# An expert stage one level deeper, as straight code, and a last stage with one load per tile

## Chip, cores and metric

The kernel runs on one core of one Trainium2 chip. The metric is the device time of one execution in microseconds (us); the lower the better. Engines are named as in the profile: PE (TensorE, matmul), PEld (its weight load), DVE (VectorE), ACT (ScalarE), POOL (GpSimd), SP (SyncE).

## What is computed

The reference adds two layers to x (16 graphs of 512 nodes, 128 features): a graph attention layer, and then a feed-forward layer in which each of the 8192 tokens goes to 2 of 8 experts. Only the second is touched here.

```python
x = x + gnn(layernorm(x), adj, W, a)
x = x + ffn(layernorm(x), Wg, bg, W1, b1, W2, b2)
# ffn: E = 8 experts, K = 2, D = 128, H = 512
gate_scores = x @ Wg.T + bg
topk_scores, topk_idx = top_k(gate_scores, 2)
combine = sum(softmax(topk_scores) * one_hot(topk_idx))
for e in range(8):
    h = relu(x @ W1[e].T + b1[e])
    y = h @ W2[e].T + b2[e]
    out = out + combine[..., e:e+1] * y
```

## The kernel before

It is one program with an instruction stream for each engine, written out by hand; semaphores order the streams, and each engine takes its own stream strictly in order. There are three stages in time.

The attention stage (until about 425 us) goes over the 16 graphs. It also normalises, gates and routes the tokens, and scatters each token's row (as two fp16 halves, a token number in column D and the code of its first expert in column D + 1) into a buffer in DRAM, `expert_rows`, grouped by expert, once for each of its two experts.

The expert stage (430 to 737 us) goes over 71 blocks of 256 such rows (`BLOCKS`, `BLK`); a table `tab` says at which row a block starts and which expert it has. For each block:

- SP loads the rows into one of four buffers `xb` (`load_rows`, L408 to L413). It waits until the block four earlier has been transposed (`bt_ready`) and its indices made (`bidx_steps`).
- PE transposes them (L1323, 4 matmuls, `bt_ready`), ACT copies the result to `xt` (L625, `xt_ready`).
- PE makes the hidden layer, the "up" product (L1338, 12 matmuls of 256 columns, `up_ready`); ACT applies bias and relu into `h32` (L632, 4 activations, `hid_ready`).
- DVE makes the indices of the output rows (L1092, L1096) and splits `h32` into two fp16 parts `hp` (L1081 the cast, L1083 the rest, `split_steps`).
- PE makes the "down" product (L1347, 24 matmuls of 128 columns, `down_ready`); DVE adds the bias into one of four `ysb` (L1102, `y_ready`).
- POOL sends the 256 rows to `expert_out` in DRAM with two indirect DMAs (L515).

The order is a software pipeline, `steps` (L343). In step s PE does: transposes of block s + 2, up of s + 1, down of s (`layers`, L1315). ACT does: `xt` of s + 2, hidden of s + 1 (`hidden`, L620). DVE does: indices and split of s + 1, bias of s (`work`, L1085). `xt`, `h32`, `hp` and the PSUM banks of transposes, up and down are two deep (`B.p`), `xb`, `ysb` and `bidx` four (`B.q`). The first four steps and the last five are straight code; between them a hardware loop runs 8 times over a body of 8 steps, with block numbers in registers. The expert number of a block is read from `tab` into a register by `value_load`: on PE in front of up (L1333), kept for the down one step later; in the first step of each loop pass, and of the straight part behind it, also a second time for the down (L1329). `blocks` (L333) does the same for SP and POOL, with a loop over four blocks.

The last stage (737 us to the end) goes over 16 tiles of 512 tokens with four buffers `yin`. The two expert outputs of token t lie in rows t and 8192 + t of `expert_out`. SP loads them with two DMAs for a tile (`load_y`, L420), each once the buffer's last store has landed; ACT scales the first (L643), DVE scales the second and adds x (L1111) and then the first (L1117); ACT issues the store (L648).

Of the kernel before, what the change touches and what calls it, by code (L numbers as in the profile page):

```python
# [33 lines left out]
P = 128  # L34
NB = 16
N = 512
D = 128
# [17 lines left out]
STEPS = 8  # L55
# [11 lines left out]
def constants(np):  # L67
# [15 lines left out]
    put(C_TOK, np.arange(TILES)[None, :] * P + r[:, None])  # L83
# [6 lines left out]
class Batch:  # L90
# [54 lines left out]
def build(nc, x, adj, W, a, Wg, bg, W1, b1, W2, b2, const, out):  # L145
    with ExitStack() as ctx:
# [15 lines left out]
        def C(k, rows=P):  # L162
# [94 lines left out]
        hp = G[:, :, :, :, :].rearrange("p a h t n -> p (a h t n)")[:, 4 * NC * BLK:8 * NC * BLK] \  # L257
            .bitcast(FP16).rearrange("p (a q c n) -> p a q c n", a=2, q=2, c=NC)
# [3 lines left out]
        bk = sb("bk", [P, 2, BT])  # L262
        bidx = sb("bidx", [P, 4, BT], I32)
        yin = adji[:, :, :, :].rearrange("p a t n -> p (a t n)").bitcast(F32) \
            .rearrange("p (b k t d) -> p b k t d", b=4, k=2, d=D)
# [37 lines left out]
            bidx_steps back0 back1 back2 back3 ld_y0 ld_y1 ld_y2 ld_y3 first_ready second_ready final_ready stored0 stored1 stored2 stored3 pool_turns dve_turns pe_turns"""  # L303
# [11 lines left out]
        yd = ybuf.rearrange("(k t p) d -> p k t d", k=2, p=P)  # L315
# [17 lines left out]
        def blocks(eng, body):  # L333
            for k in range(4):
                body(Batch(k))
            with eng.Fori(0, BLOCKS // 4 - 1) as i:
                for k in range(4):
                    body(Batch(4 + k, i, 4))
            for k in range(BLOCKS // 4 * 4, BLOCKS):
                body(Batch(k))  # L340


        def steps(eng, body):  # L343
            def fixed(s, first):
                at = lambda k: Batch(s + k) if 0 <= s + k < BLOCKS else None
                at.first = first
                return at

            def looped(u, i):
                at = lambda k: Batch(2 + u + k, i, STEPS)  # L350
                at.first = u == 0
                return at
            for s in range(-2, 2):
                body(fixed(s, s == -2))
            with eng.Fori(0, (BLOCKS - 4) // STEPS) as i:
                for u in range(STEPS):
                    body(looped(u, i))
            rest = 2 + (BLOCKS - 4) // STEPS * STEPS
            for s in range(rest, BLOCKS):
                body(fixed(s, s == rest))  # L360
# [12 lines left out]
        def _(sp):  # L373
# [60 lines left out]
        def _(pool):  # L434
# [76 lines left out]
            def send(B):  # L511
                hold(pool, S["bidx_steps"], B.n * 2 + 2, S["pool_turns"])
                hold(pool, S["y_ready"], B.n + 1, S["pool_turns"])
                for t in range(BT):
                    pool.indirect_dma_start(  # L515
                        ybuf, bass.IndirectOffsetOnAxis(ap=bidx[:, B.q, t:t + 1], axis=0),
# [6 lines left out]
        def _(act):  # L523
# [96 lines left out]
            def hidden(at):  # L620
                X, U = at(2), at(1)
# [18 lines left out]
            def first(n, q, k):  # L640
                act.wait_ge(ld_y[k], q * 32 + 32)
                for j in range(NT):
                    act.activation(yin[:, k, 0, j, :], yin[:, k, 0, j, :], ACT.Copy,  # L643
                                   scale=PR[:, 0, bass.ds(n * NT + j, 1)]).then_inc(S["first_ready"], 1)

            def store(n, k):
                act.wait_ge(S["final_ready"], n + 1)
                act.dma_start(outd[:, bass.ds(n * NT, NT), :], yin[:, k, 1]).then_inc(stored[k], 16)  # L648
# [12 lines left out]
        def _(dve):  # L661
# [716 lines left out]
```

## Time and profile before

| what | value |
|---|---|
| runs of the kernel | 794.29, 798.22, 799.16 us; median 798.22 us |
| the profiled execution | 790.41 us, its span 788.6 us |
| mean granted clock of TensorE over the span | 0.869 |
| busy share of the span | PE 68%, DVE 71%, ACT 57%, POOL 55% |

The span runs from the first to the last instruction; the 1.8 us between it and the execution's time lie around it. The profiled execution is an execution of its own, 1% under the median of the runs. A granted clock of 1.00 is TensorE at 2.4 GHz, 0.50 is 1.2 GHz.

### The profile page before, as it was taken

To read this page: it belongs to the slowest core of one execution; us is meant where nothing else is said; L and a number is where in the kernel's file an instruction comes from. 1 tells how busy PE (TensorE), PEld (TensorE's weight loads), DVE (VectorE), ACT (ScalarE), POOL (GpSimd) and SP (SyncE) were. 2 spreads that over 40 slices of the span, in tenths; PEclk is the share of its full clock that TensorE was granted. 3 is DMA by queue.
4 is the path that set the end of the run, shared out by engine and by line. 5 is a ranking of instruction groups with operands and counts; after the bars stand their busy time and mean duration, and the time that the engine had idled before them with its cause. 6 is when DMAs were issued, how large, how long until landed. Compare 5 with 4: busy or idle time off the path is not lost.

```text
span 788.6 us, 24973 instructions
## 1 busy us (share of the span) xinstructions
PE 537.5 (68%) x7570; PEld 464.6 (59%) x7571; DVE 558.8 (71%) x1645; ACT 450.7 (57%) x917; POOL 434.8 (55%) x404
## 2 busy tenths in 40 slices
PE   0548988888888788887511777777777877777100
PEld 0437887777777677776510666666666666666100
DVE  3748999889999998987660566665666656656355
ACT  0448987776677667765110666566665666555233
POOL 0014448888888888888774255554555545445100
PEclk9956999899889889998655999999999999989555
DMA  7902212232212222200134222222222222211498
GB/s 261 329 0 70 95 57 70 81 83 76 79 37 75 77 77 80 81 28 29 36 76 87 52 61 62 67 61 58 65 63 65 64 56 67 64 51 30 136 265 237
DMA packets 70470, 67.18 MB, mean 85 GB/s; under 512 B 7379, under 2 KB 54142, under 8 KB 70417
## 3 DMA queue, kind: packets, MB, share of 16 engines
q1 hardware_dynamic: 52064, 44.31, 19.6%
q0 software_dynamic: 8816, 17.46, 6.8%
q10 hardware_dynamic: 9536, 4.73, 2.2%
q8 instruction: 30, 0.49, 0.3%
q14 instruction: 24, 0.19, 0.1%
HBM read 44.16 MB, written 23.22 MB: 85 GB/s over the span
## 4 chain that ended last, share of the span: by engine, by line
DVE 28%; PE 23%; issue 20%; ACT 9%; DMA 7%; POOL 6%; another core or an unknown queue 2%; ACTq 2%; DVEq 1%; SPq 1%; POOLq 0%
PE bank L1338 9%; PE bank L1347 7%; ACT G L632 5%; DVE G L1083 4%; POOL expert_rows L467 4%; DVE G L1081 3%; DMA adji<-expert_out 3%; DVE bs L733 2%; DMA out<-adji 2%; DMA G<-in_L_ffn_W 2%; PE bank L1177 2%; DVE G L756 2%; DVE mv L736 1%; DVE T L765 1%
## 5 line engine op out<-in xcount | busy, mean ns | idle before, releaser
L515 POOL DMA_INDIRECT expert_out<-ysb,bidx x142 | 153.8, 1083 | 155.9 <-DVE ysb L1102 109.6
L632 ACT ACTIVATE G<-bank,b1s,sc 128x256 f32<-128x256 f32 x284 | 137.5, 564 | 75.2 <-PE bank L1338 68.0
L467 POOL DMA_INDIRECT expert_rows<-rowt,idx x128 | 146.0, 1141 | 49.1 <-issue 31.2
L540 ACT ACTIVATE G<-bank,s2c 128x512 uint8<-128x512 f32 x256 | 154.7, 697 | 10.2 <-PE bank L1154 10.2
L1177 PE MATMUL bank<-V,G 128*128 128x66 bf16 x3072 | 142.4, 203 | 11.0 <-issue 10.9
L1177 PEld LDWEIGHTS bank<-V,G 128*128 128x128 fp8e4 x3072 | 129.8, 103 | 23.2 <-issue 16.3
L1347 PE MATMUL bank<-W2h,G 128*128 x1704 | 109.1, 221 | 35.8 <-DVE G L1083 34.1
L1338 PE MATMUL bank<-xt,W1h 128*128 128x256 f16 x852 | 107.8, 277 | 32.1 <-issue 21.0
L1347 PEld LDWEIGHTS bank<-W2h,G 128*128 128x128 f16 x1704 | 99.3, 99 | 50.9 <-issue 50.3
L1081 DVE CAST G<-G 128x1024 f16<-128x1024 f32 x71 | 50.5, 711 | 105.4 <-ACT G L632 97.9
L1338 PEld LDWEIGHTS bank<-xt,W1h 128*128 x852 | 78.0, 99 | 53.7 <-issue 43.6
L1083 DVE TENSOR_TENSOR G<-G 128x1024 f16<-128x1024 f32 x71 | 87.0, 1225 | 2.4
L625 ACT ACTIVATE xt<-bank 128x512 f16<-128x512 f16 x71 | 42.5, 598 | 69.2 <-PE bank L1323 47.2
L1168 PE MATMUL bank<-V,edge 128*128 128x132 bf16 x768 | 67.7, 234 | 20.4 <-issue 15.7
L1168 PEld LDWEIGHTS bank<-V,edge 128*128 128x128 fp8e4 x768 | 53.5, 102 | 27.5 <-issue 27.2
L545 ACT ACTIVATE xn<-xr,nb,rs 128x128 f32<-128x128 f32 (+1 forms) x128 | 51.2, 478 | 15.5 <-DVE nb L742 15.4
L1323 PE MATMUL bank<-identh,xb 128*128 128x128 f16 x284 | 28.3, 223 | 28.0 <-DMA xb<-expert_rows 27.0
L442 POOL TENSOR_TENSOR rs<-rs,cst 128x4 f32<-128x4 f32 x32 | 41.6, 1299 | 6.3 <-POOL rs L439 6.3
L439 POOL TENSOR_SCALAR rs<-mv 128x4 f32<-128x4 f32 x32 | 19.0, 595 | 45.5 <-DVE mv L736 43.3
L457 POOL TENSOR_TENSOR V<-V 128x1056 f32<-128x1056 f32 x16 | 31.2, 1950 | 20.0 <-DVE V L870 20.0
L643 ACT ACTIVATE adji<-adji,PR 128x128 f32<-128x128 f32 x64 | 20.4, 390 | 37.1 <-DMA adji<-expert_out 37.1
L756 DVE TENSOR_TENSOR G<-G,edge 128x2048 uint16<-128x2048 uint16 x32 | 38.8, 1212 | 1.0 <-ACT G L540 1.0
(162 smaller groups left out, 870.5 us busy)
## 6 DMA issues: line engine op xcount, KB each, us to landing
adji<-in_adj SPq DMA_DIRECT2D x16, 1024.0 KB
xb<-expert_rows SPq DMA_DIRECT2D x71, 130.0 KB
adji<-expert_out SPq DMA_DIRECT2D x32, 256.0 KB, 4.2
out<-adji ACTq DMA_DIRECT2D x16, 256.0 KB, 2.9
expert_out<-ysb,bidx POOLq DMA_INDIRECT x142
G<-in_L_ffn_W SPq DMA_DIRECT2D x1, 2048.0 KB, 15.0
expert_rows<-rowt,idx POOLq DMA_INDIRECT x128
xr<-in_x SPq DMA_DIRECT2D x1, 768.0 KB, 11.5
```

What stands on the lines that cost most here:

```text
L467: pool.indirect_dma_start(xs, bass.IndirectOffsetOnAxis(ap=idx[:, Z.p, k, j:j + 1], axis=0), rowt[:, Z.p, j, :], None).then_inc(scattered[ ...
L515: pool.indirect_dma_start(ybuf, bass.IndirectOffsetOnAxis(ap=bidx[:, B.q, t:t + 1], axis=0), ysb[:, B.q, t, :], None, bounds_check=2 * TOK ...
L540: act.activation(Gs[:, M.p, h // 2, mt, :, h % 2], zb[h][:, :], ACT.Sign, bias=s2c[:, M.p, mt, h:h + 1]).then_inc(S["z_used"], 1)
L545: act.activation(dst[:, j, :], src[:, j, :], ACT.Identity, bias=nb[:, j:j + 1], scale=rs[:, j:j + 1]).then_inc(ready, 1)
L632: act.activation(h32[:, U.p, c, :], Up[U.p][c // 2][:, (c % 2) * BLK:(c % 2 + 1) * BLK], ACT.Relu, bias=b1s[:, bass.ds(ex * NC + c, 1)], s ...
L756: dve.tensor_tensor(w, w, edge[:, M.p].rearrange("p t n -> p (t n)"), ALU.bitwise_and) \
L1081: c.did(dve.tensor_copy(hp[:, U.p, 0], h32[:, U.p]))
L1083: c.did(dve.tensor_tensor(hp[:, U.p, 1], h32[:, U.p], hp[:, U.p, 0], ALU.subtract))
L1168: mm(o[:, :, HD + 1:VW], edge8[:, R.p, mt, nt * P:(nt + 1) * P], v[:, :, HD + 1:VW], start=(mt == 0 and q == 0), stop=False, skip_group_ch ...
L1177: last = mm(o[:, h, :], G8[:, R.p, h // 2, mt, nt * P:(nt + 1) * P, h % 2], v[:, h, :], start=False, stop=(part == H and mt == NT - 1 and ...
L1338: last = mm(o, w, xt[:, U.p, xq, :], start=(n == 0), stop=(n == 2))
L1347: last = mm(Yp[Y.p][:, t, :], hp[:, Y.p, hq, c, t * P:(t + 1) * P], w[wq], start=(c == 0 and n == 0 and t == 0), stop=(c == NC - 1 and n = ...
```

## The change

1. `steps` runs from step -3, and in step s PE does the transposes of block s + 3, up of s + 2 and down of s; ACT `xt` of s + 3 and hidden of s + 2; DVE indices and split of s + 2 and the bias of s.
2. `hp` gets four buffers instead of two (in the same tile `G`, whose space was free in this stage), `bidx` eight instead of four. The two DVE instructions for the indices become one, and its semaphore counts one a block.
3. The loops of `steps` and `blocks` are written out for all blocks.
4. PE reads the expert number of block s + 3 between up and down, and keeps it for the up one step later and the down three steps later.
5. The two outputs of token t lie in rows 2t and 2t + 1 of `expert_out`, so that one DMA loads a tile's outputs, 1024 bytes in a piece in place of 512.

```diff
-    put(C_TOK, np.arange(TILES)[None, :] * P + r[:, None])
+    put(C_TOK, 2 * (np.arange(TILES)[None, :] * P + r[:, None]))
...
-        self.p, self.q = base % 2, base % 4
+        self.p, self.q, self.o = base % 2, base % 4, base % 8
...
-        hp = G[:, :, :, :, :].rearrange("p a h t n -> p (a h t n)")[:, 4 * NC * BLK:8 * NC * BLK] \
-            .bitcast(FP16).rearrange("p (a q c n) -> p a q c n", a=2, q=2, c=NC)
+        hp = G[:, :, :, :, :].rearrange("p a h t n -> p (a h t n)")[:, 4 * NC * BLK:12 * NC * BLK] \
+            .bitcast(FP16).rearrange("p (a q c n) -> p a q c n", a=4, q=2, c=NC)
...
-        bk = sb("bk", [P, 2, BT])
-        bidx = sb("bidx", [P, 4, BT], I32)
+        bidx = sb("bidx", [P, 8, BT], I32)
...
-            .rearrange("p (b k t d) -> p b k t d", b=4, k=2, d=D)
+            .rearrange("p (b t k d) -> p b t k d", b=4, k=2, d=D)
...
-        yd = ybuf.rearrange("(k t p) d -> p k t d", k=2, p=P)
+        yd = ybuf.rearrange("(t p k) d -> p t k d", k=2, p=P)
...
         def blocks(eng, body):
-            for k in range(4):
-                body(Batch(k))
-            with eng.Fori(0, BLOCKS // 4 - 1) as i:
-                for k in range(4):
-                    body(Batch(4 + k, i, 4))
-            for k in range(BLOCKS // 4 * 4, BLOCKS):
-                body(Batch(k))
+            for n in range(BLOCKS):
+                body(Batch(n))
...
         def steps(eng, body):
...
+            for s in range(-3, BLOCKS):
+                body(lambda k, s=s: Batch(s + k) if 0 <= s + k < BLOCKS else None)
...
                 ge(sp, S["bt_ready"], B.n - 3)
-                ge(sp, S["bidx_steps"], B.n * 2 - 6)
+                ge(sp, S["bidx_ready"], B.n - 3)
...
-                for c in range(2):
-                    sp.dma_start(yin[:, k, c], yd[:, c, bass.ds(n * NT, NT), :]).then_inc(ld_y[k], 16)
+                sp.dma_start(yin[:, k], yd[:, bass.ds(n * NT, NT), :, :]).then_inc(ld_y[k], 16)
...
-                hold(pool, S["bidx_steps"], B.n * 2 + 2, S["pool_turns"])
+                hold(pool, S["bidx_ready"], B.n + 1, S["pool_turns"])
...
             def hidden(at):
-                X, U = at(2), at(1)
+                X, U = at(3), at(2)
...
-                ge(dve, S["down_ready"], U.n - 1)
+                ge(dve, S["down_ready"], U.n - 3)
                 c = Chain(dve, S["split_steps"], 2, U.n)
-                c.did(dve.tensor_copy(hp[:, U.p, 0], h32[:, U.p]))
+                c.did(dve.tensor_copy(hp[:, U.q, 0], h32[:, U.p]))
                 c.wait()
-                c.did(dve.tensor_tensor(hp[:, U.p, 1], h32[:, U.p], hp[:, U.p, 0], ALU.subtract))
+                c.did(dve.tensor_tensor(hp[:, U.q, 1], h32[:, U.p], hp[:, U.q, 0], ALU.subtract))
...
-                X, U, Y = at(2), at(1), at(0)
+                U, Y = at(2), at(0)
                 if U:
                     dve.wait_ge(ld_rows[U.q], U.f * 16 + 16)
-                    ge(dve, back[U.q], U.f * 16 * BT)
-                    c = Chain(dve, S["bidx_steps"], 2, U.n)
-                    c.did(dve.tensor_scalar(bk[:, U.p, :], xb[:, U.q, :, D + 1], tf[:, 5, bass.ds(U.n, 1)],
-                                            float(TOK), ALU.not_equal, ALU.mult))
-                if U:
-                    c.wait()
-                    c.did(dve.tensor_tensor(bidx[:, U.q, :], bk[:, U.p, :], xb[:, U.q, :, D], ALU.add))
+                    ge(dve, back[U.q], (U.f - 1) * 16 * BT)
+                    dve.scalar_tensor_tensor(bidx[:, U.o, :], xb[:, U.q, :, D + 1], tf[:, 5, bass.ds(U.n, 1)],
+                                             xb[:, U.q, :, D], ALU.not_equal, ALU.add).then_inc(S["bidx_ready"], 1)
                     split(U)
...
-            held = {}
+            held = [None, None, None]
+
+            def expert(B):
+                return pe.value_load(tab[0:1, 1, bass.ds(B.n, 1)], min_val=0, max_val=E - 1)
 
             def layers(at):
-                X, U, Y = at(2), at(1), at(0)
+
+                X, U, Y = at(3), at(2), at(0)
                 if X:
...
-                if Y:
-
-                    ey = held.pop("e", None)
-                    if ey is None or at.first:
-                        ey = pe.value_load(tab[0:1, 1, bass.ds(Y.n, 1)], min_val=0, max_val=E - 1)
+                ey, ex = held[0], held[2]
                 if U:
                     pe.wait_ge(S["xt_ready"], U.n + 1)
                     ge(pe, S["hid_ready"], (U.n - 1) * NC)
-                    ex = held["e"] = pe.value_load(tab[0:1, 1, bass.ds(U.n, 1)], min_val=0, max_val=E - 1)
...
+                held[:] = held[1:] + [expert(X) if X else None]
                 if Y:
                     pe.wait_ge(S["split_steps"], Y.n * 2 + 2)
                     ge(pe, S["y_ready"], Y.n - 1)
...
-                                last = mm(Yp[Y.p][:, t, :], hp[:, Y.p, hq, c, t * P:(t + 1) * P], w[wq],
+                                last = mm(Yp[Y.p][:, t, :], hp[:, Y.q, hq, c, t * P:(t + 1) * P], w[wq],
```

What is left out adapts the last stage's instructions to the new order inside `yin` (the same instructions on as many elements) and the semaphore's name.

## Rows read from the trace of the kernel before

**Rows 1.** Windows: us, busy PE, PEld, DVE, ACT, POOL, PEclk, DMA share
```profile
440.58:722.73 282.15, 219.21 (x2717) 183.44 (x2717) 177.81 (x339) 170.03 (x340) 146.37 (x135) 0.99 0.22 61
444.73:477.99 33.26, 25.60 (x321) 21.22 (x321) 21.32 (x41) 20.64 (x41) 17.64 (x16) 1.00 0.24 65
477.99:510.99 33.00, 25.52 (x320) 21.33 (x321) 21.05 (x41) 20.07 (x40) 17.62 (x17) 1.00 0.23 62
736.87:788.60 51.73, 0.00 (x0) 0.00 (x0) 28.79 (x80) 20.43 (x64) 0.00 (x0) 0.50 0.83 243
```
**Rows 2.** Waits, 467 to 700 us: engine, line <- releaser: total us, times, longest
```profile
DVE G L1081 <- ACT G L632: 73.1, 48, 4.9
...
PE bank L1347 <- DVE G L1083: 25.1, 39, 1.8
```
**Rows 3.** Timeline, loop: start, us, what [idle before <-releaser]; DVE, then PE
```profile
485.75 0.69 DVE L1081 CAST G<-G 128x1024 f16<-128x1024 f32 x1 [2.06 <-ACT G L632]
486.48 1.23 DVE L1083 TENSOR_TENSOR G<-G 128x1024 f16<-128x1024 f32 x1
...
487.84 1.50 PE L1347 MATMUL bank<-W2h,G 128*128 x24 [1.22 <-DVE G L1083]
...
489.91 1.23 DVE L1083 TENSOR_TENSOR G<-G 128x1024 f16<-128x1024 f32 x1
...
489.84 1.48 PE L1338 MATMUL bank<-xt,W1h 128*128 128x256 f16 x12 [0.28 <-issue]
491.27 1.50 PE L1347 MATMUL bank<-W2h,G 128*128 x24
...
493.41 1.48 PE L1338 MATMUL bank<-xt,W1h 128*128 128x256 f16 x12 [0.41 <-issue]
```
**Rows 4.** Timeline of PE, end of the loop and the straight part behind it
```profile
703.22 0.39 PE L1323 MATMUL bank<-identh,xb 128*128 128x128 f16 x4
703.51 1.48 PE L1338 MATMUL bank<-xt,W1h 128*128 128x256 f16 x12
...
712.27 1.48 PE L1338 MATMUL bank<-xt,W1h 128*128 128x256 f16 x12 [1.04 <-issue]
713.59 1.50 PE L1347 MATMUL bank<-W2h,G 128*128 x24
714.93 0.39 PE L1323 MATMUL bank<-identh,xb 128*128 128x128 f16 x4
715.49 0.72 PE L1338 MATMUL bank<-xt,W1h 128*128 128x256 f16 x5 [0.18 <-issue]
```
**Rows 5.** Source of L1333 on PE: duration ns min/median/max
```profile
L1333 PEldq TENSOR_LOAD <-tab x71: 297/303/492, 431.6 to 722.0; - x71
```
**Rows 6.** Timeline of POOL's sends in the loop
```profile
485.54 1.03 POOL L515 DMA_INDIRECT expert_out<-ysb,bidx  x1 [0.30 <-issue]
...
490.30 1.69 POOL L515 DMA_INDIRECT expert_out<-ysb,bidx  x1 [0.30 <-issue]
492.42 0.98 POOL L515 DMA_INDIRECT expert_out<-ysb,bidx  x1 [0.43 <-issue]
```
**Rows 7.** Timeline at the stage's start: third xt on ACT, third up on PE
```profile
436.41 0.59 ACT L625 ACTIVATE xt<-bank 128x512 f16<-128x512 f16 x1
...
440.59 1.48 PE L1338 MATMUL bank<-xt,W1h 128*128 128x256 f16 x12 [0.23 <-issue]
```
**Rows 8.** DMA queues: instruction packets, 444.73 to 477.99 and 430 to 737 us
```profile
q8 instruction: 3, 0.05, 0.6%
...
q8 instruction: 6, 0.10, 0.1%
```
**Rows 9.** Timeline of ACT: the stage's longest wait in its middle
```profile
692.78 1.93 ACT L632 ACTIVATE G<-bank,b1s,sc 128x256 f32<-128x256 f32 x4 [3.13 <-remote]
```
**Rows 10.** DMA queue q1, 742 to 786 us; then 30 to 40 us
```profile
q1 hardware_dynamic: 14829, 7.36, 57.5%
...
q1 hardware_dynamic: 1280, 2.59, 70.4%
```

More of the change, by code:

```diff
@@ L54 @@
 TAB = BLOCKS + 1
-STEPS = 8
 XS_ROWS = E * CAP + BLK
@@ L302, in build @@
             ld_rows0 ld_rows1 ld_rows2 ld_rows3 bt_ready xt_ready up_ready hid_ready split_steps down_ready y_ready
-            bidx_steps back0 back1 back2 back3 ld_y0 ld_y1 ld_y2 ld_y3 first_ready second_ready final_ready stored0 stored1 stored2 stored3 pool_turns dve_turns pe_turns"""
+            bidx_ready back0 back1 back2 back3 ld_y0 ld_y1 ld_y2 ld_y3 first_ready second_ready final_ready stored0 stored1 stored2 stored3 pool_turns dve_turns pe_turns"""
         S = {n: sem(n) for n in names.split()}
@@ L333, in blocks @@
         def blocks(eng, body):
-            for k in range(4):
-                body(Batch(k))
-            with eng.Fori(0, BLOCKS // 4 - 1) as i:
-                for k in range(4):
-                    body(Batch(4 + k, i, 4))
-            for k in range(BLOCKS // 4 * 4, BLOCKS):
-                body(Batch(k))
-        def steps(eng, body):
[L344 to L360, printed above, removed]
+            for n in range(BLOCKS):
+                body(Batch(n))
+        def steps(eng, body):
+            for s in range(-3, BLOCKS):
+                body(lambda k, s=s: Batch(s + k) if 0 <= s + k < BLOCKS else None)
         def pad_rows(eng, experts):
@@ L515, in send @@
                     pool.indirect_dma_start(
-                        ybuf, bass.IndirectOffsetOnAxis(ap=bidx[:, B.q, t:t + 1], axis=0),
+                        ybuf, bass.IndirectOffsetOnAxis(ap=bidx[:, B.o, t:t + 1], axis=0),
                         ysb[:, B.q, t, :], None, bounds_check=2 * TOK - 1, oob_is_err=False) \
@@ L640, in first @@
             def first(n, q, k):
-                act.wait_ge(ld_y[k], q * 32 + 32)
+                act.wait_ge(ld_y[k], q * 16 + 16)
                 for j in range(NT):
-                    act.activation(yin[:, k, 0, j, :], yin[:, k, 0, j, :], ACT.Copy,
+                    act.activation(yin[:, k, j, 0, :], yin[:, k, j, 0, :], ACT.Copy,
                                    scale=PR[:, 0, bass.ds(n * NT + j, 1)]).then_inc(S["first_ready"], 1)
@@ L647, in store @@
                 act.wait_ge(S["final_ready"], n + 1)
-                act.dma_start(outd[:, bass.ds(n * NT, NT), :], yin[:, k, 1]).then_inc(stored[k], 16)
+                act.dma_start(outd[:, bass.ds(n * NT, NT), :], yin[:, k, :, 1, :]).then_inc(stored[k], 16)
             for k in range(4):
@@ L1108, in second @@
             def second(n, q, k):
-                dve.wait_ge(ld_y[k], q * 32 + 32)
+                dve.wait_ge(ld_y[k], q * 16 + 16)
                 for j in range(NT):
-                    dve.scalar_tensor_tensor(yin[:, k, 1, j, :], yin[:, k, 1, j, :], PR[:, 1, bass.ds(n * NT + j, 1)],
+                    dve.scalar_tensor_tensor(yin[:, k, j, 1, :], yin[:, k, j, 1, :], PR[:, 1, bass.ds(n * NT + j, 1)],
                                              xr[:, bass.ds(n * NT + j, 1), :].rearrange("p a d -> p (a d)"),
@@ L1115, in second @@
                 dve.wait_ge(S["second_ready"], n * NT + NT)
-                yk = yin[:, k].rearrange("p c t d -> p c (t d)")
-                dve.tensor_tensor(yk[:, 1], yk[:, 1], yk[:, 0], ALU.add).then_inc(S["final_ready"], 1)
+                yk = yin[:, k]
+                dve.tensor_tensor(yk[:, :, 1, :], yk[:, :, 1, :], yk[:, :, 0, :], ALU.add).then_inc(S["final_ready"], 1)
             with dve.Fori(0, 4) as q:
```

## Prediction

> **What bounds the kernel now.** I read the page first and then, for the stage that the change touches, windows, waits and timeline. Between the third up (440.58) and the last (722.73) lie 68 steps in 282.15 us, 4.149 a step. Per step PE is busy 219.21/68 = 3.22, DVE 2.61, ACT 2.50, POOL 2.15 [rows 1]: no engine is full, so a loop of waits sets the pace. The waits name it: the cast of the split waits for ACT's relu (73.1 us in all), and 39 times of 56 PE's down waits for the split's second part (25.1 us) [rows 2]. The timeline shows one turn: cast 485.75, rest 486.48 to 487.71, down 487.84 after 1.22 us of idle PE. Where the split came early, down follows up at once: up 489.84, down 491.27, next up 493.41, a step of 3.57 [rows 3]. So the loop of waits is up, relu, split, down of one block, with only one other up and one other down to fill it. The last stage takes 51.73 us with a DMA share of 0.83 and next to idle engines [rows 1]: DMA bounds it.
>
> **The change part by part.** *One level deeper.* Down of s now waits for a split made two steps back instead of one. The way from an up to its down is about 5.9 us (from that step: 1.4 us of up until ACT can begin, up to 0.6 more until it does, relu 1.9, then 485.75 to 487.84 for the split); the old order gave it one step and 1.4 us, the new one two steps and 1.4 us, which suffices down to a step of 2.3. The 25.1 us of waits go, and what is late next is PE itself. Its step has four bounds. From below: down 1.34 (713.59 to the transposes at 714.93), transposes to up 0.29 with no gap where PE lagged behind its instruction stream (703.22 to 703.51), up 1.32 (712.27 to 713.59): 2.95 [rows 4]. From above: 3.57, the loop's unhindered step [rows 3]. Between: the straight-code step 712.27 to 715.49, 3.22, in which down did not wait and 0.18 idle stood before up [rows 4]; and PE's busy time, 3.22. I take 3.2, next to the two rows that agree. 68 x (4.149 - 3.2) = 64.5 us.
>
> *The expert number* (a load of 0.303 us, 71 times [rows 5]) moves from ahead of up to ahead of down. Queued behind it are the 24 downs, then everything of the next step. Its cover is the up in PE's queue (1.32 us); with the cover gone it costs its 0.30 to about 0.4, the idle before up in rows 3. That is what parts 2.95 from 3.57, so it is in the range already.
>
> *Straight code.* The first step of a loop pass loads two expert numbers (1.04 idle before up instead of 0.18 [rows 4]); this goes, and is part of 4.149 against 3.2. On the other side code must be fetched: the first pass, with 3 instruction packets in it, took 33.26 us, the second, with none, 33.00 [rows 1, 8]. 0.26 for 8 steps, over some 65 steps that were repeats before: 2.1 us lost. Bounds: 0 and the rival below.
>
> *One index instruction for two* (and no wait between them), eight index buffers: DVE waits 73.1/48 = 1.5 us for the relu [rows 2], so the 0.4 saved are worth 0; were DVE the bound they would be worth 0.4 a step. Four index buffers would have held the deeper DVE back until the scatter of two blocks before had landed; eight keep that wait away. Four `hp` buffers cost nothing, they lie in free space. SP's loads hang on the same two events as before, three steps ahead of their transposes; PE's idle ahead of those is not among the waits of rows 2, and I cost this at 0. Of the bound engines behind PE, ACT has 2.50 and DVE 2.61 busy in 3.2: room for 0.6 of gaps.
>
> *POOL* sends twice a block: 0.43 + 0.98 + 0.30 + 0.98 = 2.69 at its quickest, and a send can take 1.69, 0.71 more [rows 6]. With one such stretch a step it is 3.40, with two 4.11. On average a send took 146.37/135 = 1.08 [rows 1], so 2.90. It fits in 3.2. The send at 490.30 began inside the split's second part (489.91 to 491.14) and was long; the one at 485.54 had the whole cast (485.75 to 486.44) inside it and took 1.03, and the cast its usual 0.69 [rows 3, 6]. So a send seems to be held at its beginning only.
> The Trainium skill, page "SBUF — State Buffer", section "Who interferes with whom", says more: VectorE and GpSimd share one pair of ports as an exclusive lock, and whoever comes second is blocked for the whole instruction, a cast by name. The overlap at 485.54 speaks against it for the cast; a rival below follows it through.
>
> *Start of the stage.* The third up waited for the first down; now it needs only its `xt`, ready at 436.41 + 0.59 = 437.0, so up at 437.2 in place of 440.59 [rows 7]: 3.4 us. At the end the way from the last up to the end of the stage (14 us) stays.
>
> *Rows 2t and 2t + 1.* The scatter sends as many pieces of the same size: 0; no row shows neighbouring rows, I take no effect either way beyond 1 us. *One load per tile.* 32 loads of 256 KB in 512-byte packets are 16384 packets. In the last stage a packet of q1 takes 0.575 x 44 x 16 / 14829 = 27.3 ns; at the kernel's start, with 2048-byte packets, 0.704 x 10 x 16 / 1280 = 88 ns [rows 10]. On the straight line between them 1024 bytes take 47.5 ns. Loads before: 16384 x 27.3 / 16 = 28.0 us of all 16 engines; after: 8192 x 47.5 / 16 = 24.3. As DMA bounds the stage I count the 3.7 us in full. Bounds: 0 (54.6 ns, or packets not joined) and 14 (27.3 ns).
>
> **Sum.** Against the profiled execution, 790.4 (span 788.6 and 1.8 around it): 790.4 - 64.5 + 2.1 - 3.4 - 3.7 = 720.9. The runs had a median of 798.2, 7.8 above it; the same 69.5 off gives 728.7, and as the result is a median of runs I forecast **729 us**. With 3.57 for the step: 68 x 0.579 = 39.4, and no gain at the end, 757.5. With 2.95 and 3.7: 81.5 + 3.4 + 3.7 - 2.1 = 86.5, 711.7; with 14 at the end another 10 less, which I give half. The forecast's own range is 706 to 758.
>
> **Rivals.** *POOL and DVE take turns.* If every send and both parts of the split excluded one another, a step would take at least 2 x 0.98 + 0.69 + 1.23 = 3.88. Gain 68 x 0.269 + 3.4 + 3.7 - 2.1 = 23.3: 775 us. For it: the 1.69 [rows 6]. Against: the overlap at 485.54, and mean sends of 1.08. This is the rule of the Trainium skill's page "SBUF — State Buffer" made into a mechanism.
> *Code loading, the other side.* Straight code of 74 steps needs an instruction packet about every third step: the pass with 3 packets had 8 steps, so 27 more than the 6 of before [rows 8]. If each stopped PE as long as ACT once waited in mid-stage, 3.13 us [rows 9], that is 84.5 us: 798.2 - 71.6 + 84.5 = 811 us, slower. It decides from 71.6/27 = 2.65 us a packet. Against it: 0.26 for three packets [rows 1], and no packet near 692.
> *The change doesn't do what it says.* Another two-deep buffer (`y_ready` ahead of down: the bias of a block stands behind the split of two blocks later on DVE) takes the split's place, the step stays near 4.1, and the loads stay in 512-byte packets. Only the start and loop passes are gained: 68 x 0.05 + 3.4 - 2.1 = 4.7: 793 us. Against it: in a 3.2 step, counted from its transposes, up begins at 0.6, its split ends 5.9 later, the bias 0.5 after that, at 7.0; the down that needs its bank comes at 2 x 3.2 + 0.6 + 1.3 = 8.3.
>
> **Chances.** Forecast 0.79, taking turns 0.11, no effect 0.05, code loading 0.05. Differences under 1% cannot be told from none. Faster by over 1%: 0.79 + 0.11 = 0.90; same 0.05; slower 0.05. The range, 704 to 764, leaves out those three rivals' middles and little else.
>
> **What would show it.** Right: steps of 3.2 in the windows, PE busy over 90% at clock 1.00; down no longer waiting for the split; instruction packets through the whole stage without idle PE beside them; stage end near 737 - 66 = 671; a last stage of 48 us with some 8200 load packets. Wrong: POOL without idle and sends of 1.7 (taking turns); idle PE "issue" at each packet (code loading); PE waiting for DVE's bias ahead of down (no effect).

## The result, and the profile after

The changed kernel took 773.69 us (median of 10 runs, 769.81 to 785.46), the kernel before beside it 798.48 us (789.77 to 805.09): ratio 0.9725, 95% interval 0.9675 to 0.9774. It is 25 us faster where 69.5 were forecast; 729 us, and the range up to 764, were missed. Ratios here and below are of fast executions alone, while an execution over 1.5% above the fastest of its kernel stays in the medians and ranges (785.46 here, and four of the ten of `straight_only` below, at 825.58 to 854.42 us). The profiled execution of after took 775.67 us, its span 773.8.

Windows of after (columns as in [rows 1]): from the third up to the last, and the last stage.

```profile
443.92:704.36 260.44, 226.79 (x2720) 194.16 (x2718) 170.06 (x273) 167.97 (x343) 150.51 (x131) 0.94 0.25 67
...
723.82:773.80 49.98, 0.00 (x0) 0.00 (x0) 29.08 (x80) 20.43 (x64) 0.00 (x0) 0.50 0.82 252
```

The 68 steps that took 4.149 us each now take 260.44/68 = 3.830, not 3.2. PE's granted clock, 0.99 in [rows 1], is 0.94. The waits of after, 444 to 704 us, answer to [rows 2]:

```profile
ACT xt L602 <- remote: 79.3, 19, 6.8
...
DVE ysb L1075 <- remote: 40.0, 18, 4.6
...
PE bank L1320 <- issue: 23.7, 48, 1.1
...
PE bank L1310 <- issue: 8.9, 22, 0.5
```

Down (L1320) no longer waits for the split. In its place PE waits for nothing that the profile shows ("issue"), in the middle of its own products, and ACT and DVE wait at the same times, up to 6.8 us, for a releaser that the profile doesn't name. The timeline of after shows what such a stretch looks like (compare [rows 3, 4]):

```profile
465.91 1.47 PE L1310 MATMUL bank<-xt,W1h 128*128 128x256 f16 x12
...
466.36 1.13 POOL L492 DMA_INDIRECT expert_out<-ysb,bidx  x1 [1.72 <-DVE ysb L1075]
...
467.22 1.50 PE L1320 MATMUL bank<-W2h,G 128*128 x24
467.80 0.98 POOL L492 DMA_INDIRECT expert_out<-ysb,bidx  x1 [0.30 <-issue]
...
468.78 1.38 PE L1310 MATMUL bank<-xt,W1h 128*128 128x256 f16 x9
...
469.18 1.19 POOL L492 DMA_INDIRECT expert_out<-ysb,bidx  x1 [0.40 <-issue]
...
470.60 0.38 PE L1310 MATMUL bank<-xt,W1h 128*128 128x256 f16 x2 [0.43 <-issue]
...
470.68 0.98 POOL L492 DMA_INDIRECT expert_out<-ysb,bidx  x1 [0.30 <-issue]
...
471.34 0.28 PE L1310 MATMUL bank<-xt,W1h 128*128 128x256 f16 x1 [0.37 <-issue]
...
472.05 1.50 PE L1320 MATMUL bank<-W2h,G 128*128 x24 [0.42 <-issue]
472.28 0.60 ACT L602 ACTIVATE xt<-bank 128x512 f16<-128x512 f16 x1 [3.49 <-remote]
472.33 0.48 DVE L1075 SCALAR_TENSOR_TENSOR ysb<-bank,sc,b2b 128x256 f32<-128x256 f32 x1 [1.55 <-remote]
```

The first step, 465.91 to 468.78, takes 2.87: better than forecast. Then nine matmuls of up run, and the last three come in pieces, at 470.60 and 471.34, the down at 472.05: 0.7 us apart. The next up is late by some 4 us. Read along PE, it is a stall without a cause; beside it POOL has sent four times, 1.4 to 1.5 us apart. That the two belong together had to be shown. SP, which issues the row loads, has a trace of it as well: register instructions that mostly take 0.037 and 0.029 us took up to 0.69 (its line L390; count, then min/median/max ns). In the kernel before, with as many sends, they already took up to 0.70.

```profile
L390 SPq FUSED_REGOPS  x71: 3/37/693, 435.1 to 695.6; - x71
L390 SPq MOVE xb<-expert_rows x71: 3/29/684, 435.2 to 695.7; - x71
```

### The profile page after: what moved, and what is told of

It is laid out like the page before. It is cut to its first block, busy times and chain, and to the rows that moved or that the text cites. A ratio compares the mean times of both kernels' runs of the same rounds, so it can differ in the third digit from the quotient of the medians.

```text
span 773.8 us, 23649 instructions
## 1 busy us (share of the span) xinstructions
PE 542.8 (70%) x7570; PEld 474.8 (61%) x7570; DVE 543.7 (70%) x1573; ACT 446.8 (58%) x916; POOL 442.4 (57%) x404
## 4 chain that ended last, share of the span: by engine, by line
PE 37%; DVE 21%; issue 19%; DMA 8%; POOL 5%; ACT 4%; another core or an unknown queue 3%; DVEq 1%; SPq 1%; POOLq 0%; ACTq 0%
PE bank L1320 14%; PE bank L1310 13%; POOL expert_rows L444 3%; DMA adji<-expert_out 3%; PE bank L1150 3%; DVE bs L710 3%; PE bank L1300 2%; DMA G<-in_L_ffn_W 2%; DMA out<-adji 2%; DVE G L733 2%; PE bank L1141 2%; DVE mv L713 1%; ACT G L517 1%; DVE T L742 1%
## 5 line engine op out<-in xcount | busy, mean ns | idle before, releaser
L492 POOL DMA_INDIRECT expert_out<-ysb,bidx x142 | 161.9, 1140 | 127.7 <-DVE ysb L1075 75.1
L444 POOL DMA_INDIRECT expert_rows<-rowt,idx x128 | 145.7, 1138 | 47.5 <-issue 31.9
L1150 PE MATMUL bank<-V,G 128*128 128x66 bf16 x3072 | 140.3, 201 | 10.0 <-issue 9.4
L1150 PEld LDWEIGHTS bank<-V,G 128*128 128x128 fp8e4 x3072 | 127.6, 102 | 21.9 <-issue 14.3
L1320 PE MATMUL bank<-W2h,G 128*128 x1704 | 120.5, 227 | 28.2 <-issue 26.1
L1320 PEld LDWEIGHTS bank<-W2h,G 128*128 128x128 f16 x1704 | 105.8, 102 | 45.5 <-issue 44.3
L1310 PE MATMUL bank<-xt,W1h 128*128 128x256 f16 x852 | 117.9, 286 | 9.3 <-issue 8.9
L1310 PEld LDWEIGHTS bank<-xt,W1h 128*128 x852 | 84.1, 103 | 26.6 <-issue 15.0
L1058 DVE CAST G<-G 128x1024 f16<-128x1024 f32 x71 | 52.9, 745 | 54.8 <-ACT G L609 52.2
L1075 DVE SCALAR_TENSOR_TENSOR ysb<-bank,sc,b2b 128x256 f32<-128x256 f32 x71 | 34.1, 480 | 44.9 <-remote 43.1
L1300 PE MATMUL bank<-identh,xb 128*128 128x128 f16 x284 | 30.3, 235 | 26.9 <-DMA xb<-expert_rows 26.9
```

What stands on the lines that cost most here:

```text
L444: pool.indirect_dma_start(xs, bass.IndirectOffsetOnAxis(ap=idx[:, Z.p, k, j:j + 1], axis=0), rowt[:, Z.p, j, :], None).then_inc(scattered[ ...
L492: pool.indirect_dma_start(ybuf, bass.IndirectOffsetOnAxis(ap=bidx[:, B.o, t:t + 1], axis=0), ysb[:, B.q, t, :], None, bounds_check=2 * TOK ...
L1058: c.did(dve.tensor_copy(hp[:, U.q, 0], h32[:, U.p]))
L1150: last = mm(o[:, h, :], G8[:, R.p, h // 2, mt, nt * P:(nt + 1) * P, h % 2], v[:, h, :], start=False, stop=(part == H and mt == NT - 1 and ...
L1300: last = pe.transpose(XTp[X.p][:, q, t * P:(t + 1) * P], xv[:, t, q, :], identh[:, :])
L1310: last = mm(o, w, xt[:, U.p, xq, :], start=(n == 0), stop=(n == 2))
```

## The experiments

Where a table or text gives a step, it is the time from the start of the third up to that of the last, over 68, in that kernel's profiled execution, as for 4.149.

**Is it straight code? Is it the number of PE's instructions?** Three theories came first: A, PE can't take so many instructions for long; B, straight code must be fetched; C, the density of PE's own columns; with D, the forecast's rival of POOL and DVE taking turns. Loops back, the deeper pipeline kept:

```diff
-            for s in range(-3, BLOCKS):
+            for s in range(-3, 8):
...
+            with eng.Fori(0, 7) as i:
+                for u in range(8):
+                    body(looped(u, i))
+            for s in range(64, BLOCKS):
...
+                if at.first:
+                    held[:] = [expert(at(k)) for k in range(3)]
```

> The changed kernel with the expert stage's loops as hardware loops again (eight blocks a pass), all else as changed. Between its first and last up the changed kernel takes 265 us, in which PE stands still in the middle of a product for 48 us in all, in some 20 places. Theory A (issue rate: PE takes no more than some 28 of its instructions in a us for long, a step has some 105 of them, so 3.75 us): the stalls stay, first to last up 265 to 272 us, time within 1% of the changed kernel, 766 to 781 us. Rival B (straight code: the stalls are waits for instructions fetched anew): the stalls go, some 220 us from first to last up, time some 730 us. Rival D (POOL and DVE take turns): as A.

Measured 790.75 us (783.04 to 796.31), ratio to before 0.981 [0.967, 0.996]. From 510 to 690 us its DMA queues list no instruction packet at all (the two lines are all queues there), and yet PE stalls within an up, in pieces 0.7 us apart:

```profile
q1 hardware_dynamic: 11923, 5.84, 13.7%
q0 software_dynamic: 2816, 5.55, 9.1%
```

```profile
626.59 1.13 PE L1331 MATMUL bank<-xt,W1h 128*128 128x256 f16 x7
628.20 0.27 PE L1331 MATMUL bank<-xt,W1h 128*128 128x256 f16 x1 [0.48 <-issue]
628.93 0.38 PE L1331 MATMUL bank<-xt,W1h 128*128 128x256 f16 x2 [0.46 <-issue]
629.70 0.27 PE L1331 MATMUL bank<-xt,W1h 128*128 128x256 f16 x1 [0.39 <-issue]
```

So B is out as the cause of the stalls. But A expected 766 to 781 us, and this is above it: a step of 276.22/68 = 4.062 where the changed kernel has 3.830. By the ratios, 0.981 and 0.9725, whose intervals overlap, the two can't be told apart. Straight code seems to be worth something, which neither theory had; runs further down bear that out. The other half, loops written out in the kernel before:

```diff
+            for s in range(-2, BLOCKS):
+                body(fixed(s, s == -2))
```

> The kernel before with its expert stage's loops written out, no deeper pipeline. Theory A: it issues some 26 PE instructions in a us, below the rate; at most three stalls, first to last up 285 to 292 us, time within 1% of before, some 790 to 805 us. Rival B: as many steps of straight code, so some 20 stalls of 2.4 us; those that PE's idle time doesn't take up make it slower, 805 to 845 us. Rival D: as A.

Measured 800.94 us, ratio 0.991 [0.987, 0.996], and a step of 281.53/68 = 4.140. Without the deeper pipeline straight code gives about 1%, and costs nothing that the ratio shows. Then the same columns in fewer and in more PE instructions, after with 12 downs and before with 24 ups:

```diff
-                            for t in range(BT):
-                                last = mm(Yp[Y.p][:, t, :], hp[:, Y.q, hq, c, t * P:(t + 1) * P], w[wq],
+                            last = mm(Yp[Y.p].rearrange("p t d -> p (t d)"), w[wq], hp[:, Y.q, hq, c, :],
```

> The changed kernel with the down product as 12 matmuls of 256 columns (the block of W2 as weights, the tokens moving) in place of 24 of 128, so the expert outputs come out transposed within a block: the same columns, 24 PE instructions fewer in a step (81 in place of 105). Theory A: 81 at 28 in a us are 2.9 us, under the step that the products take by themselves, so the stalls go but for a few; step 3.0 to 3.1, time 720 to 735 us. Rival B: a fifth fewer instruction bytes, a fifth fewer stalls: some 763 us. Rival C (the columns that PE streams are what it is throttled for): unchanged, 766 to 781 us. Rival D: unchanged too.

```diff
-                            last = mm(o, w, xt[:, U.p, xq, :], start=(n == 0), stop=(n == 2))
+                            for t in range(BT):
+                                last = mm(o[:, t * P:(t + 1) * P], w, xt[:, U.p, xq, t * P:(t + 1) * P],
```

> The kernel before (looped) with the up product as 24 matmuls of 128 columns in place of 12 of 256: the same columns, 24 PE instructions more in a step, some 130. Theory A: 130 at 28 in a us are 4.6 us a step in place of 4.15, so 71 x 0.45 = 32 us more, some 830 us, with stalls in the middle of products as in the changed kernel. Rivals B, C and D: no stalls, the time of before but for what more weight loads cost PE itself, 798 to 806 us.

Both went against theory A. With fewer instructions the changed kernel stalled all the same and was no faster, 793.2 us (785.36 to 801.15), ratio 0.986 [0.969, 1.002], step 4.064, above what any of the four theories expected; with 24 more a step the kernel before stayed at 799.0 us, ratio 0.997 [0.991, 1.002], without such stalls, as B, C and D expected. Windows of the two:

```profile
440.71:717.07 276.36, 230.57 (x1903) 183.28 (x1901) 168.25 (x271) 168.01 (x343) 154.53 (x131) 0.90 0.23 63
```

```profile
442.85:727.35 284.50, 219.75 (x3533) 198.45 (x3533) 177.48 (x339) 169.75 (x340) 147.91 (x135) 1.00 0.22 61
```

3533 matmuls in 284.5 us went through without stalls in mid-product, 1903 in 276.4 did not. What the kernels that stall share is that between the stalls POOL's sends lie closer together, two in each step of 2.8 to 3.6 us; over the whole window, stalls included, their number is nearly that of before (131 in 276.4 us and 135 in 282.15). That became theory F.

**Is it the sends?** Once fewer, once more of them:

```diff
-                for t in range(BT):
+                for t in range(1):
                     pool.indirect_dma_start(
```

> The changed kernel with one indirect DMA a block in place of two: the second half of each block's rows isn't sent, and so that nothing unsent is read, the last stage loads its tiles from x (two loads a tile). The issue rate, straight code and PE's columns have each failed one run; new theory F: POOL's indirect sends, when they follow one another closely, hold up the instruction streams of other engines, PE's above all. Between first and last up the changed kernel sent one each 1.87 us and had 20 stalls. Theory F: the stalls go (under 5 us in the middle of products in place of 48), steps of 2.9 to 3.1 throughout, 205 to 222 us from first to last up in place of 265, time some 720 to 735 us. Rival C (PE is held for the density of its own columns): as many stalls or more, 260 to 270 us. Rival H (the row loads, one a step, hold it up): as rival C.

```diff
+                if B.p:
+                    pool.indirect_dma_start(
+                        spare, bass.IndirectOffsetOnAxis(ap=bidx[:, B.q, 0:1], axis=0),
+                        ysb[:, B.q, 0, :], None, bounds_check=2 * TOK - 1, oob_is_err=False) \
```

> The kernel before with a third send in every second block (its first 128 rows once more, to a spare buffer): 177 sends in place of 142, POOL 3.4 us of sends in a step on average, under the step of 4.15. Theory F: at the 1.87 to 1.98 us a send that the changed kernels with stalls came to, 177 sends need 330 to 350 us from first to last up in place of 290, with stalls in the middle of products, which the kernel before doesn't have; time some 835 to 860 us. Rivals C and H: PE and the loads do what they did before; no stalls, at most 10 us more for POOL's longer block, 798 to 810 us.

Half the sends: 714.28 us (711.22 to 717.9), ratio 0.898 [0.889, 0.908]. 35 sends more in the kernel before: 885.54 us (875.39 to 896.36), ratio 1.109 [1.086, 1.131], which is 2.5 us for each added send. Windows of the two, third up to last:

```profile
444.63:650.30 205.67, 204.22 (x2720) 181.53 (x2717) 166.48 (x273) 172.47 (x343) 88.96 (x66) 1.00 0.25 66
```

```profile
444.22:812.66 368.44, 251.17 (x2716) 203.35 (x2717) 180.24 (x339) 169.66 (x340) 181.26 (x169) 0.90 0.19 53
```

With half the sends PE is busy 204.22 of 205.67 us at a granted clock of 1.00, a step of 3.025; so C is out too: PE can be as dense as that. H, the row loads, is out with it: they still come one a step, and faster. Of the 54.8 us between this window and that of after, 260.44 - 226.79 - (205.67 - 204.22) = 32.2 are idle PE; the other 22.6 are PE's longer busy time on the same 2720 matmuls, at a mean granted clock of 0.94 in place of 1.00. With more sends POOL is busy for half of the 368 us only, and everything is late. F was confirmed in direction; `half_sends` came out 6 us below its 720 to 735, `more_sends` 25 us above its 835 to 860.

**What of a send?** Half its rows, half its bytes, no indices:

```diff
-                        ysb[:, B.q, t, :], None, bounds_check=2 * TOK - 1, oob_is_err=False) \
+                        ysb[0:64, B.q, t, :], None, bounds_check=2 * TOK - 1, oob_is_err=False) \
```

> The changed kernel with both sends, each of 64 rows in place of 128 (half of each block's rows isn't sent; the last stage loads from x). Same number of send instructions, half the descriptors and bytes. Theory F1 (what a send is made of, its descriptors or bytes, does it): the stalls shrink to less than half, first to last up 205 to 235 us. Theory F2 (each send instruction does it): as the changed kernel, 258 to 270 us.

```diff
-                        ysb[:, B.q, t, :], None, bounds_check=2 * TOK - 1, oob_is_err=False) \
+                        ysb[:, B.q, t, 0:D // 2], None, bounds_check=2 * TOK - 1, oob_is_err=False) \
```

> The changed kernel with both sends of 128 rows, but 64 of the 128 columns (256 bytes a row in place of 512, to a buffer of its own; the last stage loads from x). Same sends and descriptors, half the bytes. If bytes written do it, the stalls shrink to less than half, first to last up 205 to 235 us; if descriptors or the instruction do it, as the changed kernel, 258 to 270 us.

```diff
-                    pool.indirect_dma_start(
...
+                    pool.dma_start(ylin[bass.ds(B.n * BLK + t * P, P), :], ysb[:, B.q, t, :]).then_inc(back[B.q], 16)
```

> The changed kernel with each send as a plain DMA of the same 128 rows, issued by POOL as before but to consecutive rows of a buffer of its own, so without indices (the last stage loads from x). Theory F3 (the indirect instruction does it): no stalls, 205 to 225 us from first to last up. Theory F4 (any DMA that POOL issues does it): stalls as in the changed kernel, 255 to 275 us.

Each of these three ran once. Half the rows, 786.44 us, and half the bytes, 775.84, changed nothing for the better (269.20 and 263.88 us for the 68 steps, after 260.44). Plain DMAs of the same rows by the same engine: 707.37 us, and the window is that of half the sends:

```profile
439.29:644.93 205.64, 204.22 (x2720) 181.52 (x2718) 166.69 (x273) 172.88 (x343) 94.77 (x133) 1.00 0.32 88
```

They go through the same software queue with as many packets (the page's third part, `direct_sends`, then after):

```profile
q0 software_dynamic: 8816, 18.37, 7.7%
```

```profile
q0 software_dynamic: 8816, 17.46, 7.1%
```

So it is neither the packets on the queue nor the data: it goes with the indirect instruction, whatever it carries. Two things changed along with the indices: the plain DMAs write consecutive rows, and each keeps POOL busy for 0.54 us in the median in place of 0.98. Plain DMAs to scattered rows weren't tried, but half as many scattered rows changed nothing. And POOL's time in a send isn't what stalls PE: in `half_sends` a send takes 1.34 us in the median, longer than in after, and PE doesn't wait.

```profile
L493 POOL DMA_INDIRECT expert_out<-ysb,bidx x71: 977/1344/1978, 451.4 to 659.2; - x71
```

Is it slow itself, or does it only hold up others? 64 of them with nothing beside them:

```diff
             blocks(pool, send)
+            for m in range(64):
+                pool.indirect_dma_start(
+                    spare[m // 8], bass.IndirectOffsetOnAxis(ap=bidx[:, (m % 8 // 2 + 7) % 8, m % 2:m % 2 + 1], axis=0),
```

> The changed kernel with 64 more indirect sends of 128 rows, to spare buffers, behind the last block and ahead of the last stage, where PE, ACT and DVE have nothing to do. It measures what a send costs when it is all there is. Theory F5 (POOL can send every 1.28 us, 0.98 and 0.30 between, for as long as one likes, and what closely spaced sends hold up is other engines): 82 to 90 us more, 64 times 1.28 and a landing. Theory F6 (sends are served one each 1.9 to 2.1 us, and a backlog holds up everything): 120 to 137 us more, with sends of 1.6 to 1.8 us.

852.7 us in its one run, 79 more than the changed kernel, just under F5's 82 to 90: each took 0.98, one every 1.28 (from 717.8 to 798.7). A send alone isn't slow; F6 is out.

```profile
L500 POOL DMA_INDIRECT spare<-ysb,bidx x64: 978/978/982, 717.8 to 798.7; - x64
```

**Was the kernel before held up too, and what is straight code worth?** The last question needs the sends out of the way. Each of these three has the edit of `half_sends`, on the kernel before, on the deeper looped one and on the straight one of before:

> The kernel before with one send a block in place of two (half of each block's rows isn't sent; the last stage loads from x). Theory F (sends that follow one another closely hold up PE's instruction stream): before sends one each 2.04 us and has one stall in the stage, at its end; the loop of waits sets its pace, so it stays, 283 to 290 us from first to last up, time 788 to 802 us. Rival F' (the sends already hold the kernel before): as the changed kernel with half the sends, far under that, below 260 us from first to last up.

> The changed kernel with its expert stage in hardware loops and one send a block (half of each block's rows isn't sent; the last stage loads from x): with the sends out of the way it tells what the straight code is worth. The straight kernel with half the sends took 211.0 us from first to last up. If straight code saves the loop's own cost: 217 to 228 us (three expert numbers read at the start of each of seven passes, some 1 us each, and waits against registers), 720 to 735 us in all. If straight code costs fetching: 205 to 211 us, some 710 us.

> The kernel before with its expert stage's loops written out and one send a block (half of each block's rows isn't sent; the last stage loads from x); no deeper pipeline. The same kernel with loops took 268.7 us from first to last up. If straight code is worth what it was in the deeper pipeline (248.4 to 211.0): 230 to 250 us. If it is worth only what it was with all sends (290.0 to 289.5): 265 to 269 us.

They took 766.0 us (ratio 0.964 [0.958, 0.970]), 751.15 (0.942 [0.937, 0.946]) and, one run, 739.21. The first expectation missed: the kernel before gains 30 us, 21.5 of them in the 68 steps, though nothing stalled in its products; from first to last up it takes 268.7 us, between the 283 of F and the 260 of F'. The second took 248.4 us there, more than the 217 to 228 expected, the third 243.2, inside its 230 to 250. The steps of all eight, in us:

| pipeline, code | two sends a block | one send |
|---|---|---|
| before, loops | 4.149 | 260.68/68 = 3.834 |
| before, straight | 4.140 | 235.24/68 = 3.459 |
| deeper, loops | 276.22/68 = 4.062 | 244.04/68 = 3.589 |
| deeper, straight (the change) | 3.830 | 3.025 |

The second send costs 0.32, 0.68, 0.47 and 0.81 a step: the faster a pipeline is without it, the more. With one send the straight code is worth 0.38 and 0.56 a step, 25 and 38 us over 68 steps; with two it is worth 0.01 and 0.23. More than half of the loop's price in `looped_half_sends` stands ahead of the first up of a pass: the step that leads to it takes 5.1 to 6.0 us, eight times (seven passes and the straight part behind them), in all some 21 of the 38 us over the straight code's 3.025. The other steps take mostly 3.2 to 3.6. One pass begins so, with the clock lower behind its idle time (a mean of 0.75 from 585.8 to 592.6, 1.00 from there to 598):

```profile
588.04 2.56 PE L1332 MATMUL bank<-xt,W1h 128*128 128x256 f16 x12 [2.24 <-issue]
...
592.58 1.47 PE L1332 MATMUL bank<-xt,W1h 128*128 128x256 f16 x12
...
595.45 1.47 PE L1332 MATMUL bank<-xt,W1h 128*128 128x256 f16 x12
```

Where the sends held up the kernel before without a stall is seen in its waits: ACT's relu waited 56.8 us for the up that PE had made, and with one send 24.8 (467 to 700 us, before and `before_half_sends`):

```profile
ACT G L632 <- PE bank L1338: 56.8, 44, 1.8
```

```profile
ACT G L632 <- PE bank L1338: 24.8, 49, 1.3
```

**Is closeness enough?** The attention stage sends eight times a graph, six of them with only one addition of POOL's between the first two and the other four, and PE stands still there in the same kind of pieces in both kernels. Its sends spread over POOL's other work, in two ways:

```diff
                 if p2:
                     rstd1(p2)
+                if m4:
+                    scatter(m4, 1)
...
                 if m2:
                     rstd2(m2)
                 if m4:
-                    scatter(m4, 1)
+                    scatter(m4, 2)
```

> The changed kernel with POOL's eight scatters of the attention stage spread over a graph: where two, then two, then four of them stood together, each pair stands between two of POOL's other jobs, which come later for it. The same number of sends. Theory F, by closeness: the stall of some 2.1 us of idle PE that each graph has in the middle of PE's sums goes or halves, the attention stage ends 12 to 30 us earlier, time 744 to 762 us. If only the rate over a long time counts, or if POOL's later jobs hold up more than the stalls did: within 1% of the changed kernel or slower, 766 to 790 us.

```diff
                     scatter(m4, 2)
-                    scatter(m4, 3)
                 if m1:
                     add(m1, 1)
+                if m4:
+                    scatter(m4, 3)
```

> The changed kernel with the last two of a graph's eight scatters in the attention stage behind POOL's second addition, so that no more than four stand together with nothing between in place of six, and nothing that other engines wait for comes later but the next graph's low parts. Theory F, by closeness: the stall of each graph halves or goes, attention ends up to 20 us earlier, 750 to 768 us. If the later low parts hold up PE instead, as in the run that spread all of them: 774 to 790 us.

787.97 us (ratio 0.988 [0.984, 0.993]) and 774.44 (0.978 [0.966, 0.989]): the first is slower than the changed kernel, the second the same. PE's waits from 220 to 360 us say why. After:

```profile
PE bank L1186 <- DVE mxp L805: 8.7, 4, 2.9
PE bank L1141 <- issue: 8.0, 20, 0.5
PE bank L1150 <- issue: 4.9, 12, 0.5
```

`spread_scatter`:

```profile
PE bank L1142 <- DVE T L743: 13.1, 5, 3.4
PE bank L1187 <- DVE mxp L806: 12.5, 6, 3.1
PE bank L1142 <- issue: 2.5, 1, 2.5
```

`late_scatter`:

```profile
PE bank L1128 <- ACT G L518: 21.0, 6, 3.7
PE bank L1151 <- issue: 0.9, 2, 0.4
```

The "issue" waits of the two lines of after, 12.9 us in 32 pieces, nearly go with the number of sends unchanged: all that the views list are 3.0 us in 3 pieces in the first and 1.9 in 6 in the second. That fits closeness but doesn't show it, as PE now waits for ACT or DVE instead (25.6 and 21.0 us in the lines above), and such a wait can hide a hold-up of its stream. In this stage it isn't PE that the time hangs on. No version here beats the changed kernel with all its rows sent.

## Why the prediction missed

*The loop of waits* was read rightly, but not all of it was the loop. Down stopped waiting for the split, and where nothing is in the way a step takes 2.87 (465.91 to 468.78), even less than the forecast's 3.2 and its lower bound of 2.95. Yet 0.32 of the 4.149 were due to the second send already then (3.834 with one). It doesn't stand in the longest row of [rows 2]: the cast still waits 70.1 us for the relu with one send. What fell is the relu's wait for the up, 56.8 to 24.8, which the forecast didn't read, and down's wait for the split, 25.1 to 14.8.

*"What is late next is PE itself"*, and of POOL: *"2.90. It fits in 3.2."* This is the step that failed. It asked whether POOL has time for two sends in a step, and it has: POOL's busy time is 150.51 of 260.44 us. It didn't ask what a send does to other engines, and so put that at nothing; with one send in place of two, or plain DMAs in place of indirect ones, the step is 3.025 or 3.024 and PE stands still nowhere in its products. The term 68 x (4.149 - 3.2) = 64.5 came to 68 x (4.149 - 3.830) = 21.7. With the sends replaced by plain DMAs it would be 68 x (4.149 - 3.024) = 76.5. The long send of 1.69 in [rows 6] was rightly taken for one that DVE held, but what it lengthens is POOL's time, and POOL had time to spare.

*Straight code* was counted as 2.1 us lost. It lost nothing that shows. The rival's sum had 27 instruction packets more than the 6 of before; 74 x 3/8 is 28 in all, and so it came out. Through the stage of after these 28 went by on the queue of [rows 8], and as many through that of `half_sends`, whose PE was busy throughout (430 to 723 us of after, 430 to 655 of the other):

```profile
q8 instruction: 28, 0.46, 0.7%
```

```profile
q8 instruction: 28, 0.46, 0.8%
```

Its gain was left in the step's estimate; with one send it is 25 to 38 us, and the extra expert number that [rows 4] shows, 1.04 in place of 0.18 in each of eight passes, is by estimate some 7 us of it. What else a loop costs (registers in the waits, the branch) wasn't taken apart. The Trainium skill, page "Runtime: NRT & Kernel Launch", section "Instruction fetch mechanics", says that a taken branch out of the window held makes the engine fetch before it goes on, and gives this as a reason to unroll. Here the passes of `looped_half_sends` begin some 2.2 us late, and between 520 and 660 us its queues carry no instruction packet, so what a pass costs in that loop was no such fetch.

*The start of the stage*: the third up came 7.91 us after the first before, and 443.92 - 438.95 = 4.97 in after: 2.94 gained, 3.4 forecast: right to 0.5 us.

```profile
438.95 2.75 PE L1310 MATMUL bank<-xt,W1h 128*128 128x256 f16 x12
...
443.92 1.25 PE L1310 MATMUL bank<-xt,W1h 128*128 128x256 f16 x10
```

*The expert number* and *the index instruction* at 0: no wait of after names either. No run took them apart.

*The last stage*: 51.73 to 49.98, 1.75 of the 3.7. Over more executions the two-load form took 51.73, 52.77, 53.15 and 53.4 us (before, `straight_only`, `more_instr`, `more_sends`), the one-load form 49.98, 50.24, 51.13, 52.4, 49.1 and 50.1 (after, `deep_looped`, `down256`, `spread_scatter`, `late_scatter`, `sends_alone`): 2.3 us between the means. The packet was a little dearer than the straight line said; from 728 to 772 us,

```profile
q1 hardware_dynamic: 7538, 7.47, 54.1%
```

0.541 x 44 x 16 / 7538 = 50.5 ns where 47.5 were taken. That makes the loads 2.1 us shorter, about what was measured. The mechanism holds, the size was off.

*The rest of the account.* From the last up to the last stage it took 14.14 us and now 19.46: one more stall. And the attention stage, which the change doesn't touch, ended later in this execution: the first up at 438.95 in place of 432.68; in the runs that leave that stage alone it stands anywhere from 432.68 to 439.29. 2.94 + 21.7 - 5.3 + 1.75 - 6.3 = 14.8, which is 788.6 - 773.8.

*The rivals.* "POOL and DVE take turns" gave 775 us and the median is 773.69, but by its time alone. Half of its mechanism is there: sends do wait for DVE. In after, 97 of the 100 sends between 450 and 704 us that began while the cast or the split's second part ran ended 0.80 to 0.90 us behind it, as the one of [rows 6] did (491.99, after 491.14). But the same holds for 64 of the 66 sends of `half_sends` between 451 and 650 us, and there PE has no wait. What would cost time is the other half: by it DVE, and with it the step, would wait for the sends. That would show as a steady step of 3.88 and as parts of the split that are late. It is the rule of the Trainium skill's page "SBUF — State Buffer", section "Who interferes with whom", followed to its end; the trace agrees with it for the sends that come second. The steps are 2.9 to 3.1 for the most part, with one of 4 to 8.5 every few, and the cast takes 694 ns in the median before and after (711 and 745 in the mean, which is 2.4 us more in all):

```profile
L1081 DVE CAST G<-G x71: 693/694/991, 436.5 to 726.9; 128x1024 f16<-128x1024 f32 x71
```

```profile
L1058 DVE CAST G<-G x71: 682/694/953, 442.9 to 711.8; 128x1024 f16<-128x1024 f32 x71
```

and plain DMAs from the same engine, beside the same DVE work, hold up nothing (a step of 3.024). "Code loading" is excluded by the 28 packets above, "no effect" by the waits.

**What stays open.** By what path an indirect send holds up the instruction streams of PE and SP, and why PE bears several close sends before it stands, isn't shown. Nor is how close is too close, or why 12 downs of 256 columns stalled more than 24 of 128.

## What to carry to other kernels

An engine with idle time can still cost others theirs: before making a loop tighter, ask not only whether each engine's work fits in the shorter step, but what each does to the others at that pace, and try one run with that work halved. Count indirect sends as instructions, not as rows or bytes: here the second send of a block cost 0.3 us a step in the kernel before and 0.8 in the changed one. Keeping them apart is worth a try, but gained no time in the two runs here that did it. A rival whose time comes true isn't yet the cause; all of its signs in the trace have to be there, and half of this one's were, in a kernel without stalls too.

## What was not expected of the hardware

- Indirect DMAs of POOL, 128 rows each, run at one every 1.28 us for as long as they are alone (64 in a row); beside a busy PE, two in each step of 2.9 us stop PE's stream every few steps in the middle of a product, piece by piece some 0.7 us apart, for 1 to 5 us.
- Half the rows or half the bytes make that no better; plain DMAs on the same queue, to consecutive rows, don't do it at all.
- An indirect send that begins while DVE runs the cast or the split's second part ends some 0.85 us after that instruction (97 of 100 in after), so that it can take 1.97 in place of 0.98; this alone doesn't slow PE.
- 35 of them more made a kernel 86 us slower, 2.5 us each, with POOL busy half of the time.
- SP's register instructions, 0.03 to 0.04 us, took up to 0.69 in after, 0.70 in the kernel before, and 0.16 at most with half the sends (`half_sends`, its line L390):

```profile
L390 SPq FUSED_REGOPS  x71: 37/37/42, 435.4 to 641.4; - x71
L390 SPq MOVE xb<-expert_rows x71: 29/29/156, 435.5 to 641.5; - x71
```
